# GNN layer stack on one core: one of the four gathers of a superchunk replaced by node mask products in six instead of four of every eight superchunks of the MLP pass

### Which function is being tuned?

```python
h = jnp.maximum(_layernorm(x), 0.0); x = x + L0(h)   # gather src, scale, segment_sum, dense, gelu, dense
h = jnp.maximum(_layernorm(x), 0.0); x = x + L1(h)
#   L1: h = relu(concat([x[dst], x[src] - x[dst]]) @ W1 + b1)
#       h = relu(h @ W2 + b2)
#       out = segment_max(h, dst)
h = jnp.maximum(_layernorm(x), 0.0); x = x + L2(h)   # weighted mean over edges, two dense maps
h = jnp.maximum(_layernorm(x), 0.0); x = x + L3(h)   # two relational convolutions, 8 edge types
```

### Which lines change?

The list of superchunks of a turn that take their fourth 128 rows by product goes from 0, 2, 4, 6 to 0, 1, 2, 4, 5, 6 in pass 1. Pass 2 has that list already. Nothing else changes:

```diff
-BY_PRODUCT = {1: (0, 2, 4, 6), 2: (0, 1, 2, 4, 5, 6), 3: (1, 3, 5, 7), 4: (1, 3, 5, 7)}
+BY_PRODUCT = {1: (0, 1, 2, 4, 5, 6), 2: (0, 1, 2, 4, 5, 6), 3: (1, 3, 5, 7), 4: (1, 3, 5, 7)}
 TYPED = (3, 4)
 MASK_AHEAD = {1: 3, 2: 3, 3: 6, 4: 6}
 TYPE_AHEAD = 2
 PICK_AHEAD = {1: 1, 2: 1, 3: 3, 4: 3}
```

### Where does the old version spend its time?

How to read it: one execution, slowest core, us unless ns; L and a number is a source line. 1 busy time by engine, 2 the same in 40 slices (tenths; PEclk the granted TensorE clock), 3 DMA queues, 4 the chain that set the end, 5 groups by cost and what they waited for, 6 DMA issues and landing times. The chain is left out here.

```text
span 8705.7 us, 166743 instructions
## 1 busy us (share of the span) xinstructions
PE 6760.0 (78%) x47814; PEld 4801.8 (55%) x47814; DVE 5677.7 (65%) x10584; ACT 1855.6 (21%) x4749; POOL 5988.0 (69%) x5797
## 2 busy tenths in 40 slices
PE   3788867778877568888888677787787788877874
PEld 3677755555655356666666455555554455555543
DVE  9999876666666665555555566666665566666664
ACT  0577623333333200000000211111111111111110
POOL 2221277777777767777777677777777677777777
PEclk7999989999999789999999899998988888999997
DMA  5300034444444322222222322222222322222222
GB/s 192 154 16 15 25 81 115 116 116 114 116 117 115 86 60 78 78 79 79 78 78 77 102 76 75 75 76 75 73 75 78 102 75 73 75 76 74 75 72 63
DMA packets 696071, 734.83 MB, mean 84 GB/s; under 512 B 344179, under 2 KB 407027, under 8 KB 693108
## 3 DMA queue, kind: packets, MB, share of 16 engines
q1 hardware_dynamic: 396198, 327.23, 12.7%
q0 software_dynamic: 185600, 197.76, 11.2%
q10 hardware_dynamic: 114198, 208.88, 6.4%
HBM read 428.29 MB, written 305.03 MB: 84 GB/s over the span
## 5 line engine op out<-in xcount | busy, mean ns | idle before, releaser
L830 POOL DMA_INDIRECT gat<-typed_table,idx x2738 | 2796.1, 1021 | 897.3 <-issue 703.7
L830 POOL DMA_INDIRECT gat<-node_table,idx x2640 | 2668.2, 1011 | 839.8 <-issue 720.9
L1869 PE MATMUL ps<-big 128*128 128x320 bf16 x14700 | 2328.4, 312 | 133.9 <-DVE big L1342 133.5
L1869 PE MATMUL ps<-shared,big 128*128 128x320 bf16 x11760 | 1911.2, 327 | 50.2 <-DVE big L1342 50.2
L1869 PEld LDWEIGHTS ps<-big 128*128 128x128 bf16 x14700 | 1482.2, 102 | 757.7 <-DVE big L1342 112.0
L1869 PEld LDWEIGHTS ps<-shared,big 128*128 128x128 bf16 x11760 | 1254.5, 107 | 626.7 <-issue 50.5
L1933 PE MATMUL ps<-ident,gat 128*128 128x128 f32 x3136 | 649.0, 290 | 1112.5 <-DVE gat L1438 836.3
L928 ACT COPY dmp<-ps 128x256 f32<-128x256 f32 x1568 | 580.4, 370 | 3133.2 <-PE ps L1887 3124.1
L1933 PEld LDWEIGHTS ps<-ident,gat 128*128 128x128 f32 x3136 | 382.6, 145 | 1488.3 <-issue 1469.2
L1355 DVE SCALAR_TENSOR_TENSOR picked_nodes<-node_ids,nodes_in_groups,ps 128x320 f32<-128x320 f32 x882 | 478.9, 543 | 933.4 <-PE ps L1869 575.8
L1433 DVE COPY idx<-srct_i 128x4 int32 (+1 forms) x784 | 140.3, 179 | 1257.9 <-DMA gat<-typed_table,idx 1257.8
(11 more groups left out here) (314 smaller groups left out, 7211.0 us busy)
## 6 DMA issues: line engine op xcount, KB each, us to landing
scan_rows<-dmp ACTq DMA_DIRECT2D x784, 256.0 KB
flags<-keep_and_type_rows SPq DMA_DIRECT2D x784, 128.0 KB
spread_table<-tsl SPq DMA_DIRECT2D x101, 576.0 KB
shared<-spread_table SPq DMA_DIRECT2D x196, 288.0 KB
group_rows<-node_group_rows SPq DMA_DIRECT2D x392, 128.0 KB
gat<-typed_table,idx POOLq DMA_INDIRECT x2738
gat<-node_table,idx POOLq DMA_INDIRECT x2640
typed_table<-shared SPq DMA_DIRECT2D x20, 1280.0 KB, 4.5
```

Of the source, the lines that this page charges most:

```text
L830: nc.gpsimd.indirect_dma_start(gat[:, k, g // ST, g % ST, :], None, table[:, :], bass.IndirectOffsetOnAxis(ap=idx[:, k, g:g + 1], axis=0)) ...
L1869: last = nc.tensor.matmul(product_bank(q, n), by[:, half(q, n), a, :], rows[:, t, a, :, :].rearrange("p d b -> p (d b)"), start=a == 0 and ...
```

### What were the times without the change?

| | before |
|---|---|
| median of the timed runs | 8674.9 us |
| profiled execution, its own time | 8707.55 us |
| span of its trace | 8705.7 us |
| PE busy | 6760.0 us (78%) |
| PE weight loads busy | 4801.8 us (55%) |
| DVE busy | 5677.7 us (65%) |
| ACT busy | 1855.6 us (21%) |
| POOL busy | 5988.0 us (69%) |

### What happened to the run time?

Change in run time: +3.1%.

The changed kernel takes 8946.38 us (8940.18 to 8950.8) against 8676.81 us for the kernel before in the same comparison: a ratio of 1.031, 95% interval 1.0292 to 1.0328, or 270 us more. The MLP pass carries the loss: from its first to its last activation at L918 (392 in either kernel) it takes 1769.6 us before (1194.5 to 2964.1) and 2020.5 us after (1199.5 to 3220.0), 251 us more. Where the other 19 of the 270 us lie is open: what follows the pass takes 20 us less, not more, in the trace of the changed kernel. In the pass GpSimd issues 98 gathers fewer (2,542 of the node table instead of 2,640), and TensorE multiplies 98 products more.

What follows compares the result with a forecast made beforehand. TensorE was to replace GpSimd as the MLP pass's limit: 3.44 + 4.75 + 2 x 6.4 = 21.0 us per four steps, 5.25 each, 5.4 with the clock, against 4.53; 0.87 x 392 = 340 us more, 9010 us (8890 to 9110).

Steps and rivals of the forecast that it cites:

- GpSimd's saving: MLP pass: 98 gathers fewer, worth 127 us if nothing else became the limit; forecast as lost off the path.
- The stalled step: MLP pass, product directly after another: waits for the last pick in the one bank, 1.65 + 4.75 = 6.4 us.
- The step without product and its successor: TensorE in the MLP pass: 3.44 us to the next product's start, then 4.75 us, 8.19 us for two steps.
- The term that was mis-sized: MLP pass matmuls: granted clock of 0.94 stretches them some 6%, about 0.2 us a superchunk, partly hidden in waits.
- The rival that was named: MLP pass: pipeline absorbs waits for picks and masks; 60 us less, 8615 us; chance 0.05 for faster.
- both of its steps: MLP pass: waits for picks and masks are absorbed; TensorE's work alone then makes four steps 17.5 us, 4.37 each.

### Why was the prediction right?

- **Direction and size.** The forecast was 9010 us, 8890 to 9110; it came to 8946 us, within the range, with 270 us lost where 340 had been forecast.
- **The main cause.** A product that follows directly on another waits until VectorE has picked the rows out of the one PSUM bank that the MLP pass has for products. With a second bank and the same work, the ratio to the kernel before fell from 1.031 to 1.0065 (1.0048 to 1.0082): 213 of the 270 us. With the list of before (0, 2, 4, 6) the same second bank moved nothing (1.0006, 0.9997 to 1.0016). The length of the MLP pass in the traces says the same: 1769.6 us before, 2020.5 with the change, 1807.8 with the change and the second bank. So the wait comes from the neighbouring superchunks of the new list, not from the bank alone.
- **The rest** is TensorE's own pace. With the wait for the bank gone a superchunk takes 4.62 us against 4.53 before (1807.8 and 1769.6 us for the pass). The added 30 matmuls in every fourth superchunk and the wait for masks, 85.0 us in 1400 or 0.28 us a superchunk, are in it. Leaving out 40 of 180 product matmuls of eight superchunks took 187 us off the changed kernel; had that work been on the path one to one it would have been 265, but the waits for picks grew from 0.46 to 0.66 us a superchunk.
- **GpSimd's saving is off the path**, as forecast. With the 98 gathers put back and all else as changed, the ratio stayed at 1.0312 (1.0295 to 1.0329) and the MLP pass at 2020.6 us. The gathers merely shortened the wait for a free slot. The 127 us that they are worth at 1.30 us each could be had only where GpSimd remained the limit.
- **The stalled step**, one whose product has to wait for the pick of the product before, was put at 6.4 us from the times in the kernel before, and measured 6.23 and 6.36 us. The step without product and its successor were put at 8.19 and measured 8.03 us. Together that is 5.16 us a superchunk in one cycle where 5.25 had been put.
- **The term that was mis-sized is the clock.** The prediction took the granted clock of 0.94 over from the kernel before, stretched the matmuls by 6% for it, and went from 5.25 to 5.4 us a superchunk; at 5.25 it would have said 282 us more. The granted clock in the MLP pass was 1.00 after the change. In the kernel before TensorE ran out of gathered rows: 197.5 us of waits for gathers between 1300 and 2700 us, the longest 3.5 us, and after one of 2.24 us the twelve matmuls of a product took 3.00 instead of 1.80 us; a stretch of 6 us behind a wait of 3.40 us had a granted clock of 0.50, the level of 1.2 GHz in place of 2.4. From 1300 to 2700 us 38 of 154 products began slow, each behind a wait for a gather of 1.48 to 3.51 us, but after one of 2.70 us the twelve matmuls took 1.79 us, so the length of the single wait doesn't settle it. In the changed kernel no wait for a gather and no slow product is left. The kernel before, with one bank or two, waits for gathers there and has a clock of 0.94 or 0.95; the four kernels with the new list don't, and have 1.00. No run took those waits away alone, so that they are the cause of the lower clock is read from the traces and not shown by a run.

The Trainium skill, page "TensorE: Matmul & The Clock Gate", section "HAM oscillation — how this bites in real kernels", describes this pattern, a wait for DMA after which the next matmuls start cold. The trace agrees in part: the twelve matmuls took 3.00 against 1.80 us behind one such wait of 2.24 us, and the clock was 0.94 against 1.00 in the mean, but behind a wait of 2.70 us the matmuls were not slow.

- **The rival that was named**, in which the pipeline absorbs the waits and the kernel takes 8615 us, fell on both of its steps. The wait for picks was not absorbed (0.46 us a superchunk), and even with it taken out TensorE stayed slower than GpSimd had been, 4.62 against 4.53 us, as the wait for masks stays: without its 0.28 us it would be 4.34, about the 4.37 that the rival had for TensorE's work alone.

The Trainium skill, page "Perfetto Trace Analysis", section "Optimization Strategy", says that the same gap repeating on the engine that should be saturated can mean that there isn't enough SBUF or PSUM for the next tile. By that rule the repeated 0.9 to 1.0 us ahead of each stalled product points at the bank; the run with a second bank agrees.

### What carries over to other kernels?

When work moves from one engine to another, work out the receiving engine's own cycle from a stretch of the timeline in which it is not starved, with the waits inside it, and compare that cycle with the giver's pace. Busy shares don't show this: in the middle of the MLP pass TensorE was 80% busy before and 85% after. A buffer that suffices for every second step becomes a wait as soon as two neighbouring steps use it, so look up how many copies there are before work is packed more densely; and if a limiting engine starves TensorE, work out the time at the higher clock too, as the clock here was 1.00 in every kernel in which TensorE no longer waited for gathers.

### What was not expected of the hardware?

The granted clock rose from 0.94 to 1.00 with TensorE only a little busier (1194.75 against 1269.83 us of 1500), while its idle time moved from waits of up to 3.5 us for gathers to waits of 0.9 to 1.1 us for picks and masks, ahead of the products of three steps in four. The sum of the idle time doesn't explain it: with two thirds of the added matmuls left out TensorE was busy for 1105.26 of 1400 us, less than the 1117.59 us of the kernel before, and the clock was 1.00 against 0.94. Nor does the length of a single wait alone, though 19 of the 20 products of the kernel before behind waits of 3 us or more began slow. The kernel with fewer matmuls waited up to 2.2 us for picks, and behind a wait of 2.16 us twelve matmuls took 1.79 us, while in the kernel before they took 3.00 us behind a wait of 2.24 us and 1.79 us behind one of 2.70 us. What decides between the two levels stays open here.
